# Attention of a transformer block with sin and cos of 64 channels in one set of 128 rows

### What is the reference?

```python
# x: (2, 2048, 256); 16 heads of 16 channels
xn = _layernorm(x)
qkvu = xn @ Wqkvu.T + bqkvu            # q, k, v, u
q, k = silu(q), silu(k)
th = theta * idx                       # one angle per channel and position
q = concat([q * cos(th), q * sin(th)]) # k alike: 32 channels per head
out = (q @ k.T) @ v                    # per head, no softmax, no mask
out = u * (layernorm(out) * ln_w + ln_b)
attn = out @ Wout.T + bout
# a second branch, all of it 256 x 256 products
xr, xk = mix(mu_r, xn), mix(mu_k, xn)  # with the position before
ffn = sigmoid(xr @ W_r.T) * (square(relu(xk @ W_k.T)) @ W_v.T)
result = x + attn + ffn
```

### Which lines change?

q is no longer rotated by VectorE into separate sin and cos halves of 128 channels. SyncE copies each 64 rows of silu(q) twice, below each other, into its slot, and GpSimd multiplies the slot in place by a table whose upper 64 rows are sin and lower 64 rows cos. The k-v matrix is stored in the same order of rows, 4 groups of 64 columns; it is turned by GpSimd, with a copy whose halves are swapped by DMA, for three blocks of a sequence into slots of their own. Attention then takes one matmul of 128 rows and 64 columns for a group where two of 128 columns were summed for each 128 channels. q_aff is free once q is copied; the normalised attention of the blocks before the tail uses xk_mix in its place.

```diff
+R = 64
+GROUPS = 4
...
-        rot_t = sb("rot_t", [P, C, 2, BLK])
-        q_rot = sb("q_rot", [P, Q_SLOTS, C, 2, BLK])
+        rot_t = sb("rot_t", [P, GROUPS, BLK])
+        q_rot = sb("q_rot", [P, Q_SLOTS, GROUPS, BLK])
...
-        kv_bd = sb("kv_bd", [P, 2, C, P])
-        kv_turn = sb("kv_turn", [P, 2, C, P])
+        kv_bd = sb("kv_bd", [P, GROUPS, R])
+        kv_swap = sb("kv_swap", [P, GROUPS, R])
+        kv_turn = sb("kv_turn", [P, NBLK, GROUPS, R])
+        kv_part = kv_turn[:, 0]
+        rows = kv_turn[:].rearrange("p n g e -> p (n g e)")[:, 0:P + D]
+        sel_in, b_k = rows[:, 0:P], rows[:, P:P + D]
+        zeros = kv_bd[:].rearrange("p g e -> p (g e)")[:, 0:P]
...
+        def aff_of(c):
+            return xk_mix if c < TAIL - 1 else q_aff
...
+            def spread_q(u, j):
+                sp.wait_ge(q_ready, 2 * u + j + 1)
+                wait(sp, o_done, 2 * (u - Q_SLOTS + 1))
+                if u == 1:
+                    sp.wait_ge(rot_ready, 2)
+                    sp.wait_ge(rot_turned, 4)
+                elif u == 2:
+                    sp.wait_ge(w_lo_ready, 2)
+                elif u == 3:
+                    sp.wait_ge(mix_lo_ready, 3)
+                for half in range(2):
+                    for s in range(2):
+                        sp.dma_start(q_rot[R * s:R * s + R, u % Q_SLOTS, 2 * j + half], q_aff[R * half:R * half + R, j]
+                                     ).then_inc(q_spread[j], 16)
+
+            def swap_kv(n):
+                sp.wait_ge(kv_bd_ready, n + 1)
+                wait(sp, kv_turned, (NBLK - 1) * n)
+                for s in range(2):
+                    sp.dma_start(kv_swap[R * s:R * s + R], kv_bd[R - R * s:2 * R - R * s]).then_inc(kv_swapped, 16)
...
             load_x(2)
+            spread_q(0, 0)
+            spread_q(0, 1)
             for s in range(1, U):
                 if s > LAG:
                     store_y(s - 1 - LAG)
+                spread_q(s, 0)
+                spread_q(s, 1)
                 if s + 2 < U:
                     load_x(s + 2)
+                if s % NBLK == NBLK - 1:
+                    swap_kv(s // NBLK)
...
+            def turn_kv(c):
+                n, p = c // NBLK, c % NBLK
+                done = (NBLK - 1) * n + p - 1
+                by = turn[:, 0, C:C + GROUPS, p:p + 1].to_broadcast([P, GROUPS, R])
+                by_swapped = turn[:, 2, C:C + GROUPS, p:p + 1].to_broadcast([P, GROUPS, R])
+                pool.wait_ge(kv_bd_ready, n + 1)
+                pool.wait_ge(kv_swapped, 32 * (n + 1))
+                pool.wait_ge(block_neg, 1)
+                wait(pool, kv_turned, done)
+                wait(pool, o_done, 2 * (c - NBLK + 1))
+                nc.gpsimd.tensor_tensor(kv_part, kv_swap[:], by_swapped, ALU.mult).then_inc(kv_scaled, 1)
+                nc.gpsimd.tensor_tensor(kv_turn[:, p], kv_bd[:], by, ALU.mult).then_inc(kv_scaled, 1)
+                pool.wait_ge(kv_scaled, 2 * (done + 1))
+                nc.gpsimd.tensor_tensor(kv_turn[:, p], kv_turn[:, p], kv_part, ALU.add).then_inc(kv_turned, 1)
+
+            def rotate_q(u, j):
+                pool.wait_ge(q_spread[j], 64 * (u + 1))
+                at = slice(2 * j, 2 * j + 2)
+                nc.gpsimd.tensor_tensor(q_rot[:, u % Q_SLOTS, at], q_rot[:, u % Q_SLOTS, at], rot_t[:, at], ALU.mult
+                                        ).then_inc(q_rot_ready, 1)
...
+                if c == 0:
+                    for p in range(1, NBLK):
+                        turn_kv(p)
                 if s + 2 < U:
                     rstd_x(s + 2, parts(s + 2), slice(0, T))
+                if s == 1:
+                    pool.wait_ge(rot_t_ready, 4)
+                    rotate_q(0, 0)
+                    rotate_q(0, 1)
+                rotate_q(s, 0)
+                rotate_q(s, 1)
                 if f_of(s) is not None:
                     add_residual(f_of(s))
+            turn_kv(TAIL + 1)
             for c in range(TAIL, U):
                 rstd_o(c, 0)
                 rstd_o(c, 1)
+                if c < U - 2:
+                    turn_kv(c + 2)
...
-                wait(act, q_rot_ready, 2 * u)
-                wait(act, g_lo_ready, 2 * done_c(u))
+                wait(act, q_spread[j], 64 * u)
...
+                wait(act, g_lo_ready, 2 * min(done_c(f + 1), TAIL - 1))
...
-                wait(act, q_rot_ready, 2 * min(c + LAG + 1, U))
-                wait(act, g_lo_ready, 2 * c)
-                nc.scalar.activation(q_aff[:, j], turn_ps[:, j], ACT.Identity, bias=lnb[:, j:j + 1], scale=lnw[:, j:j + 1]
+                if c < TAIL - 1:
+                    act.wait_ge(xk_lo_ready, c + LAG)
+                elif c == TAIL - 1:
+                    act.wait_ge(q_spread[j], 64 * U)
+                else:
+                    act.wait_ge(g_lo_ready, 2 * c)
+                nc.scalar.activation(aff_of(c)[:, j], turn_ps[:, j], ACT.Identity, bias=lnb[:, j:j + 1], scale=lnw[:, j:j + 1]
...
-            def scale_kv(c):
-                p = c % NBLK
-                act.wait_ge(kv_bd_ready, c // NBLK + 1)
-                act.wait_ge(block_neg, 1)
-                wait(act, o_done, 2 * (c - 1 if c % NBLK == 1 else c))
-                for j in range(C):
-                    nc.scalar.activation(kv_turn[:, :, j], kv_bd[:, :, j], ACT.Copy, scale=turn[:, 0, j, p:p + 1]
-                                         ).then_inc(kv_scaled, 1)
...
-            def turned_rot(i, j):
-                act.wait_ge(rot_turned, 2 * i + j + 1)
-                (sine, cosine)[i](rot_t[:, j, 1 - i], rot_ps[i][j][:]).then_inc(rot_t_ready, 1)
+            def turned_rot(g):
+                act.wait_ge(rot_turned, g + 1)
+                act.wait_ge(rot_consts, 4)
+                nc.scalar.activation(rot_t[:, g], rot_ps[g][:], ACT.Sin, bias=rot_shift[:], scale=rot_scale[:]
+                                     ).then_inc(rot_t_ready, 1)
...
-            def rotate_q(u, j):
-                dve.wait_ge(q_ready, 2 * u + j + 1)
-                wait(dve, o_done, 2 * (u - Q_SLOTS + 1))
-                nc.vector.tensor_tensor(q_rot[:, u % Q_SLOTS, j], q_aff[:, j].unsqueeze(1).to_broadcast([P, 2, BLK]),
-                                        rot_t[:, j], ALU.mult).then_inc(q_rot_ready, 1)
...
+                    wait(dve, kv_swapped, 32 * n)
+                    by_s = kv_acc[:, :, 0:G].rearrange("p (c s) e -> p s c e", c=C)
+                    by_block = kv_bd[:].rearrange("p (c b) e -> p b c e", c=C)
                     for h in range(BLOCKS):
-                        half = slice(G * h, G * h + G)
-                        ins = nc.vector.tensor_tensor(
-                            kv_bd[half, :, :, G * h:G * h + G].rearrange("p s c e -> p c s e"),
-                            kv_acc[half, :, 0:G].rearrange("p (c s) e -> p c s e", c=C),
-                            mask[half].unsqueeze(1).unsqueeze(1).to_broadcast([G, C, 2, G]), ALU.mult)
+                        of, b, e0 = slice(G * h, G * h + G), h // 2, G * (h % 2)
+                        for s in range(2):
+                            to = slice(R * (1 - s) + e0, R * (1 - s) + e0 + G)
+                            ins = nc.vector.tensor_tensor(by_block[to, b, :, e0:e0 + G], by_s[of, s],
+                                                          mask[of].unsqueeze(1).to_broadcast([G, C, G]), ALU.mult)
                     ins.then_inc(kv_bd_ready, 1)
-
-            def turn_kv(c):
-                p = c % NBLK
-                dve.wait_ge(kv_scaled, 2 * (c - c // NBLK))
-                for j in range(C):
-                    for s in range(2):
-                        ins = nc.vector.scalar_tensor_tensor(kv_turn[:, s, j], kv_bd[:, 1 - s, j], turn[:, 1 + s, j, p:p + 1],
-                                                             kv_turn[:, s, j], ALU.mult, ALU.add)
-                ins.then_inc(kv_turned, 1)
...
-                if c_of(s + 1) is not None and c_of(s + 1) % NBLK:
-                    turn_kv(c_of(s + 1))
...
             def attend(c, h):
-                kv = kv_turn if c % NBLK else kv_bd
+                kv = kv_turn[:, c % NBLK] if c % NBLK else kv_bd[:]
                 pe.wait_ge(q_rot_ready, 2 * c + 2)
                 pe.wait_ge(kv_bd_ready, c // NBLK + 1)
                 wait(pe, kv_turned, c - c // NBLK)
                 for i in range(2):
                     t = 2 * h + i
-                    for ch in range(C):
-                        for s in range(2):
-                            ins = nc.tensor.matmul(o_ps(c, h)[:, i * D + ch * P:i * D + (ch + 1) * P],
-                                                   q_rot[:, c % Q_SLOTS, ch, s, t * P:(t + 1) * P], kv[:, s, ch],
-                                                   start=s == 0, stop=s == 1)
+                    for g in range(GROUPS):
+                        ins = nc.tensor.matmul(o_ps(c, h)[:, i * D + g * R:i * D + (g + 1) * R],
```

(90 more changed lines are left out.)

13 lines of the change are left out of this document (removed).

### What does the profiler show before the change?

How to read it: one execution, slowest core, us unless ns; L and a number is a source line. 1 busy time by engine, 2 the same in 40 slices (tenths; PEclk the granted TensorE clock), 3 DMA queues, 4 the chain that set the end, 5 groups by cost and what they waited for, 6 DMA issues and landing times.

```text
span 264.7 us, 6087 instructions
## 1 busy us (share of the span) xinstructions
PE 249.7 (94%) x2260; PEld 207.4 (78%) x2260; DVE 211.1 (80%) x489; ACT 190.0 (72%) x361; POOL 41.4 (16%) x63
## 2 busy tenths in 40 slices
PE   7798999699969999999999999999999999999993
PEld 7576886487748787888889887888889879988973
DVE  2796797874695599889867889589767999979895
ACT  1869688839933993889638991789736995899760
POOL 2130200030004000440122203040012301412100
PEclk9999999999998999999999999999999999999998
DMA  7810000213201220312060200700060001510114
GB/s 239 320 64 2 4 1 0 82 20 61 82 0 25 57 80 4 45 37 79 2 148 14 79 4 4 158 0 2 2 152 10 0 4 79 129 32 37 46 79 159
DMA packets 4780, 15.51 MB, mean 59 GB/s; under 512 B 528, under 2 KB 1168, under 8 KB 4624
## 3 DMA queue, kind: packets, MB, share of 16 engines
q1 hardware_dynamic: 3600, 11.37, 11.5%
q0 software_dynamic: 1008, 3.67, 8.6%
q10 hardware_dynamic: 144, 0.09, 0.2%
HBM read 10.94 MB, written 4.19 MB: 57 GB/s over the span
## 4 chain that ended last, share of the span: by engine, by line
PE 78%; ACT 9%; DVE 6%; issue 4%; DMA 1%; POOL 0%; DVEq 0%; ACTq 0%; POOLq 0%
PE ch_ps L1097 20%; PE tok_ps L1079 17%; PE ch_ps L1090 14%; PE tok_ps L1149 9%; PE ch_ps L1122 8%; PE turn_ps L1160 3%; PE kv_ps L1135 2%; PE turn_ps L1063 2%; PE tok_ps L1084 2%; ACT x_in L340 1%; DMA x_in<-x_tm 1%; PE kv_ps L1149 1%; DVE ka_lo L830 1%; DVE q_rot L754 1%; DVE stats L657 1%
## 5 line engine op out<-in xcount | busy, mean ns | idle before, releaser
L364 ACT ACTIVATE k_sb<-tok_ps 128x256 f32<-128x256 f32 x32 | 12.3, 384 | 41.8 <-PE tok_ps L1084 41.7
L748 DVE TENSOR_TENSOR k_rot<-k_sb,rot 128x512 f32<-128x512 f32 x32 | 21.7, 688 | 10.9 <-ACT k_sb L364 10.0
L282 POOL TENSOR_TENSOR rstd<-ve,neg_half 128x2 f32<-128x2 f32 x16 | 18.1, 1133 | 70.8 <-DVE nmr L685 70.8
L273 POOL TENSOR_TENSOR rstd<-ve,neg_half 128x4 f32<-128x4 f32 (+1 forms) x9 | 9.8, 1086 | 121.2 <-DVE nmr L669 121.2
L1090 PE MATMUL ch_ps<-xn_hi,w_hi 128*128 128x512 f32 x64 | 26.1, 407 | 0.0
L1090 PE MATMUL ch_ps<-xn_hi,w_lo 128*128 128x512 f32 x64 | 25.3, 395 | 0.0
L1090 PE MATMUL ch_ps<-xn_lo,w_hi 128*128 128x512 f32 x64 | 25.2, 394 | 0.0
L1079 PE MATMUL tok_ps<-w_hi,xn_hi 128*128 128x512 f32 x64 | 20.4, 400 | 1.1 <-issue 0.6
L1079 PE MATMUL tok_ps<-w_hi,xn_lo 128*128 128x512 f32 x64 | 20.1, 396 | 0.0
L1079 PE MATMUL tok_ps<-w_lo,xn_hi 128*128 128x512 f32 x64 | 20.1, 395 | 0.0
L754 DVE TENSOR_TENSOR q_rot<-q_aff,rot_t 128x1024 f32<-128x1024 f32 x16 | 18.9, 1219 | 0.2 <-ACT rot_t L476 0.2
(11 more groups left out here) (160 smaller groups left out, 691.4 us busy)
## 6 DMA issues: line engine op xcount, KB each, us to landing
y<-x_cm POOLq DMA_DIRECT2D x7, 512.0 KB, 5.5
out<-y SPq DMA_DIRECT2D x7, 512.0 KB, 2.9
x_in<-x_tm SPq DMA_DIRECT2D x6, 512.0 KB, 3.3
q_rot<-w_qkvu SPq DMA_DIRECT2D x2, 512.0 KB, 5.3
q_rot<-w_mix SPq DMA_DIRECT2D x1, 1024.0 KB, 8.5
x_in<-x_tm SPq DMA_DIRECT2D x2, 256.0 KB, 3.9
k_act<-x_tm SPq DMA_DIRECT2D x1, 512.0 KB, 6.5
y<-x_cm SPq DMA_DIRECT2D x1, 512.0 KB, 3.4
```

Of the source, the lines that this page charges most:

```text
L282: nc.gpsimd.tensor_tensor(rstd2[:, at], ve2[:, at], neg_half[:, at], ALU.pow).then_inc(rstd2_ready, 1)
L364: nc.scalar.activation(k_sb[:, t], tok_ps[t % 2][:, 0:D], ACT.Silu).then_inc(k_ready, 1)
L748: nc.vector.tensor_tensor(k_rot[:, t], k_sb[:, t].unsqueeze(1).to_broadcast([P, 2, D]), rot[:, :, t], ALU.mult).then_inc(k_rot_ready, 1)
```

### What were the times without the change?

| what | value |
|---|---|
| median of 3 runs | 266.1 us |
| the profiled execution, its time | 266.62 us |
| the profiled execution, its span | 264.7 us |
| PE busy | 249.7 us (94%) |
| PEld busy | 207.4 us (78%) |
| DVE busy | 211.1 us (80%) |
| ACT busy | 190.0 us (72%) |
| POOL busy | 41.4 us (16%) |
| chain that ended last | PE 78%, ACT 9%, DVE 6%, issue 4% |

### What was predicted before the run?

The prediction took TensorE to bound the kernel and summed 266.1 - 2.5 (start and tail) - 1.5 (attention) to about 262 us, range 250 to 266.5, with GpSimd's multiplications hidden.

### Did it help?

Change in run time: +4.1%.

The changed kernel takes 276.63 us (median of 4 runs, 276.07 to 277.4) against 266.1 us before: ratio 1.0413, 95% interval 1.038 to 1.0445. It is 10.5 us slower. The profiled execution has a span of 275.5 us, 10.8 us more than the 264.7 us before.

What follows compares the result with a forecast made beforehand.

Steps and rivals of the forecast that it cites:

- TensorE sets the end: Whole kernel: TensorE practically never idle from 110 us on, busy 30.00 of 30 us between 170 and 200 us.
- Attention with 64 columns saves only 1 to 2 us: Attention on TensorE: loading 128 columns, about 110 ns, becomes the limit; saves 1 to 2 us; two chances in three.
- The other branch: Attention on TensorE: if streaming sets the pace, a pass falls from 117 to about 64 ns, saving 13.6 us.
- VectorE and ScalarE are relieved: Start and tail: less VectorE and ScalarE work saves 2 to 3 us of 8.4 us idle TensorE time.
- GpSimd's multiplications take at most 10 us a block: q rotations on GpSimd: 10 us a block fits 25 us free in 30; needed four blocks later, so hidden.
- The strongest way to a slower end: Normalisation of eight blocks: GpSimd's queue and SBUF use delay each 1 us; 8 us lost against 4 gained, 270 us.
- The copies of q by DMA: Before attention: eight added DMA copies per block, given no cost in the sum.

### Why was the prediction wrong?

The prediction was 262 us, range 250 to 266.5, and gave "slower" a chance of 0.09. The kernel took 276.63 us, 10.5 us more than before. Below, a step is the time from the last k-v projection of one block to that of the next on TensorE; step 4 begins with block 4's.

**Main cause of the outcome.** GpSimd multiplies q in place for 41.8 us, and while one of these operations of 2.4 to 3.2 us runs, VectorE's operations with two tensors in SBUF wait. The same operations of VectorE take some 26.6 us more than before, in k_rot (the rotation of k, 688 to 983 ns in the mean), xk_mix (the mix for the second branch, 748 to 1277 ns) and others, and TensorE, full before, waits for them: 21.3 us idle in place of 15.0. With these multiplications alone left out the kernel took 263.5 us, 13.1 us less, and VectorE was busy for 192.6 us in place of 216.7. With GpSimd occupied a little longer (46.3 us) by powers of four elements a row it took 268.6 us, with VectorE's operations at their old length. So at least 8.0 us of the 13.1 go with the traffic in SBUF. The other 5.1 us are what that run lost to work queued behind a busy GpSimd; the greater part of it fell in step 2, where TensorE's 3.3 us of waiting in the changed kernel came from two stretched xk_mix (5.68 us), so the queue's share in the changed kernel isn't shown. With multiplications of the same amount added to the kernel before, and nothing else of the change, it went from 266.1 to 273.6 us. The page "SBUF — State Buffer" of the Trainium skill (Who interferes with whom) says that a VectorE instruction with two SBUF inputs contends with a GpSimd instruction that reads SBUF, that one in a mode that takes both ports contends with GpSimd too, and that the shared pair is an exclusive lock, on which the one that comes second blocks for the whole instruction. The trace agrees: xk_mix lasts at most 2894 ns, about its own 737 plus most of a rotation, and the final addition of y, which has one tensor in PSUM, kept within 739 to 752 ns even at 138.8 and 140.2 us beside a rotation. The cast to xn_hi, with one SBUF input, once took 2724 ns in place of 694, beside a rotation; that it runs in such a mode isn't shown.

**Step by step.**

- *TensorE sets the end, and is full from 110 us on.* Right, and it is why the delay counts: work that reaches a full TensorE late is lost at once. But the prediction took it that in the middle nobody waits for VectorE, which has 6.5 us free in 30; much of VectorE's work stands in chains between two TensorE products, and there it has none. With 2.3 us of rotation put on VectorE shortly ahead of the gating of y, step 5 took 34.1 us in place of 30.3.
- *Attention with 64 columns saves only 1 to 2 us, since the weight load is the limit.* The choice was right, the size too hopeful: 116 ns for a pass against 117, though 64 columns are streamed in place of 128, so 18.8/160 x 256 = 30.1 us became 18.5/160 x 256 = 29.6 us. That the load sets this pace is the reading that fits; no run changed the columns of the load. The other branch's 64 ns a pass and 13.6 us follow from no row (half of 117 ns is 59 ns, and 15 us). The page "TensorE: Matmul & The Clock Gate" of the Trainium skill (LDWEIGHTS, loading the stationary operand) gives a load of 128 columns 107 ns whatever the rows, by which an estimate for the 256 passes would be 27.4 us; the traces' 30.1 and 29.6 us lie above it.
- *VectorE and ScalarE are relieved, worth 2 to 3 us at the start and the tail.* The size is right, the place half: with the multiplications left out the kernel takes 263.5 us, 2.6 us less than before. Its step 2 takes 23.3 us in place of 27.1, while the step of block 0 takes 19.5 us in place of 17.4, and the tail saves nothing (65.3 us from the last k-v projection on, against 64.7).
- *GpSimd's multiplications take at most 10 us a block, GpSimd has 25 us of 30 free, and a rotated q is needed four blocks later, so this hides.* This is the step that failed. GpSimd's own time was below the bound (two rotations 5.3 us a block) and q was never late. But in the sum its cost was looked for on GpSimd alone and put at nothing. Operations that nobody waits for still held up VectorE, and cost 13.1 us, at least 8.0 of them by the traffic in SBUF. Where it fell: in step 4, two xk_mix took 5.65 us instead of 1.5, late statistics and normalisation followed, TensorE sat idle for 2.6 us before a product and its granted clock between 115 and 135 us is 0.91 in the mean; the step took 34.4 us in place of 29.6. In step 2 it cost 4.4 us (27.7 us against 23.3 with the multiplications left out), which ate up what the relief of VectorE had gained there. The tail lost 3.9 us against the kernel before in the same way, with gating by u at 2.88 us in place of 0.69.
- *The strongest way to a slower end: rotations queued ahead of the inverse square roots and GpSimd's use of SBUF, 1 us for each of eight blocks, 270 us.* The mechanism was the right one, but it was left out of the sum, and "slower" got a chance of 0.09; its size was 13.1 us, not 8, and it came in lumps (4.8 us in step 4, none in steps 3 and 5), not as 1 us a block.
- *The copies of q by DMA.* Counted as nothing. With them in and the multiplications out the kernel is 2.6 us faster than before, so they cost less than the relief of VectorE and the attention gave; their own cost wasn't measured.

**What stays open.** The turning of kv on GpSimd can cost too: with the rotation on VectorE, nearly at its old places, step 4 took 31.6 us with it and 29.6 without. But with no rotation at all step 4 took 29.7 us with it, and in the changed kernel itself that part wasn't separated. Both runs with the rotation back on VectorE stayed at 274.5 and 274.6 us. By their chains the rotations stood badly in the tail or at the step's end; whether a well placed one in the new layout reaches 264 us wasn't tried.

### What carries over to other kernels?

Before giving idle GpSimd elementwise work on SBUF, look at what VectorE does at the same time: if its operations have two tensors in SBUF and a full engine waits for them, each GpSimd operation can delay VectorE by about its own length (here 2.2 us in one of 0.69), however much slack GpSimd has. Price the two engines together, at the places where they meet. Narrower products saved next to nothing on TensorE here (29.6 us against 30.1), where each has its own load of 128 columns: look at the loads, not only at the columns streamed. And before work is moved within an engine's order, look where that engine waits: the kernel before had two rotations in its last step where the runs that moved them stood idle for 2.2 us, and rotated only then.

### What was not expected of the hardware?

- VectorE and GpSimd hold each other off for whole operations: 5.65 us for two VectorE operations of 0.75 us beside two GpSimd operations, and GpSimd's operation on 704 elements took from 1357 to 4388 ns.
- An idle TensorE costs more than the idle time: after 2.6 us idle at 123.6 us it runs for a while at the lower of its two levels (1.2 and 2.4 GHz; the mean granted clock between 115 and 135 us is 0.91; with the multiplications left out it is 1.00 between 120 and 150 us). Over the run it is busy for 4.5 us longer with the same 2260 instructions.
- GpSimd needs 2.4 us at its shortest for 128x1024 products against VectorE's 1.22 us, about twice as long (the page "GPSIMD Engine Reference" of the Trainium skill, Elementwise — side-by-side cycle accounting, has 1.96 times for an addition; the trace agrees).
